# Two graph attentions: the order of TensorE's products in a round, the banks of its transposes, and the start of the second attention

### Which function is being tuned?

```python
x = _layernorm(x + _L0_gnn_ref(x, adj, L0_gnn_W, L0_gnn_a), axis=-1)      # first attention
x = _layernorm(x + _L1_gnn_ref(x, adj, L1_gnn_weight, ...), axis=-1)      # three GRU steps
x = _layernorm(x + _L2_gnn_ref(x, adj, L2_gnn_W, L2_gnn_a), axis=-1)      # second attention
x = _layernorm(x + _L3_gnn_ref(x, adj, L3_gnn_a0, ..., L3_gnn_bias), axis=-1)

def _L2_gnn_ref(h, adj, W, a):          # the first attention is alike, without the elu
    Wh = jnp.einsum('bnd,de->bne', h, W)                 # the features
    a1, a2 = (a[:Dout], a[Dout:])
    e = (Wh @ a1)[:, :, None] + (Wh @ a2)[:, None, :]    # the scores
    e = jax.nn.leaky_relu(e, negative_slope=LEAKY_ALPHA)
    e = jnp.where(adj > 0, e, NEG_INF)
    alpha = jax.nn.softmax(e, axis=-1)
    return jax.nn.elu(jnp.einsum('bij,bjd->bid', alpha, Wh))
```

### What does the change do?

In both attentions the transposed states go to banks 4 and 5 as long as round g // 2 + lag is at most 8, and to 2 and 3 after that. The wait for ScalarE's copies of them moves from the features to the transposed weights. In the second attention the features stand ahead of the scores in TensorE's round, as they did in the first. The first round of the second attention stands ahead of the last step of the GRU's normalisation on TensorE and ScalarE; the transposes of the last four normalised groups move into rounds 1 and 2 of the second attention (`left_over`), through banks 4 and 5, and their normalisation on ScalarE into `second_norm` around round 1.

```diff
--- before.py
+++ after.py
@@ -266,13 +266,20 @@
                     body(i * 2 + h, h, lambda k: True)
             for j in range(last, n + 2):
                 body(j, j % 2, lambda k: j - k < n, lambda u: with_norm(j, u))
-            for j in range(n + 2, n + 5):
-                for u in range(2):
-                    with_norm(j, u)
+
+        def left_over(i):
+
+
+            return [NG - 4 + 2 * (i - 1) + u for u in range(2)] if i in (1, 2) else []
 
         def gru_first(body):
 
             return [lambda j=j: body(j, j, lambda k: k <= j) for j in range(2)]
+
+        def state_bank(g, lag):
+
+
+            return (4 if g // 2 + lag <= PAIRS else 2) + g % 2
 
         def into_gru(first, lag, gru):
 
@@ -412,10 +419,13 @@
             def first_transpose(g):
                 S = G0
                 eng.wait_ge(S["norm"], at(g))
-                eng.wait_ge(S["whev"], min(at(g, -4), ALL))
+                if state_bank(g, 4) >= 4:
+                    eng.wait_ge(S["ptev"], at(g, -4))
+                else:
+                    eng.wait_ge(S["whev"], ALL)
                 eng.wait_ge(S["ht"], at(g, 2))
                 eng.wait_ge(S["th"], at(g, 2))
-                x_transpose(flat(X[:, g]), 2 + g % 2).then_inc(S["tr"], 1)
+                x_transpose(flat(X[:, g]), state_bank(g, 4)).then_inc(S["tr"], 1)
 
             def first_attention(i, live):
                 S = G0
@@ -426,9 +436,6 @@
                     for u in range(2):
                         g = (i - 1) * 2 + u
                         eng.wait_ge(S["whev"], at(g, 2))
-                        if live(4):
-                            eng.wait_ge(S["ht"], at(g, 6))
-                            eng.wait_ge(S["th"], at(g, 6))
                         for b in range(GB):
                             last = pair_product(PS[:, 2 + u, cols(b)], TP[:, g, 0, cols(b)], TP[:, g, 1, cols(b)],
                                                 WR[:, 0, :], WR[:, 1, :])
@@ -449,6 +456,9 @@
                         g = (i - 1) * 2 + u
                         eng.wait_ge(S["exp"], at(g))
                         eng.wait_ge(S["ptev"], at(g, 2))
+                        if live(4):
+                            eng.wait_ge(S["ht"], at(g, 6))
+                            eng.wait_ge(S["th"], at(g, 6))
                         for b in range(GB):
                             last = eng.transpose(PS[:, 4 + u, cols(b)], WK[:, 6 + u, cols(b)], idf[:])
                         last.then_inc(S["pt"], 1)
@@ -463,13 +473,31 @@
 
             def second_attention(i, live):
                 S = G2
+                for u, g in enumerate(left_over(i)):
+                    eng.wait_ge(L1["norm"], at(g))
+                    if i == 2:
+                        eng.wait_ge(S["ptev"], at(u))
+                    x_transpose(flat(X[:, g]), 4 + u).then_inc(L1["tr"], 1)
                 if live(5):
                     for u in range(2):
                         g = (i - 5) * 2 + u
                         eng.wait_ge(S["norm"], at(g))
-                        eng.wait_ge(S["whev"], at(g, -6) if live(2) else ALL)
+                        if state_bank(g, 5) >= 4:
+                            eng.wait_ge(S["ptev"], at(g, -6))
+                        else:
+                            eng.wait_ge(S["whev"], ALL)
                         eng.wait_ge(S["ht"], at(g, 2))
-                        x_transpose(flat(X[:, g]), 2 + u).then_inc(S["tr"], 1)
+                        x_transpose(flat(X[:, g]), state_bank(g, 5)).then_inc(S["tr"], 1)
+                if live(1):
+                    if i == 1:
+                        eng.wait_ge(L1["y"], ALL)
+                        eng.wait_ge(L1["xt"], at(NG - 5))
+                    for u in range(2):
+                        g = (i - 1) * 2 + u
+                        eng.wait_ge(S["whev"], at(g, 2))
+                        for b in range(GB):
+                            last = mm(PS[:, 2 + u, cols(b)], TF(g)[:, cols(b)], VR[:])
+                        last.then_inc(S["wh"], 1)
                 if live(0):
                     for u in range(2):
                         g = i * 2 + u
@@ -480,18 +508,14 @@
                             last = mm(PS[:, u, cols(b)], TF(g)[:, cols(b)], V1[:], start=False)
                         last.then_inc(S["e"], 1)
                 if live(1):
-                    for u in range(2):
-                        g = (i - 1) * 2 + u
-                        eng.wait_ge(S["whev"], at(g, 2))
+                    for g in left_over(i):
+                        eng.wait_ge(L1["xt"], at(g))
+                    for u in range(2):
+                        g = (i - 1) * 2 + u
+                        eng.wait_ge(S["exp"], at(g))
+                        eng.wait_ge(S["ptev"], at(g, 2))
                         if live(5):
                             eng.wait_ge(S["ht"], at(g, 8))
-                        for b in range(GB):
-                            last = mm(PS[:, 2 + u, cols(b)], TF(g)[:, cols(b)], VR[:])
-                        last.then_inc(S["wh"], 1)
-                    for u in range(2):
-                        g = (i - 1) * 2 + u
-                        eng.wait_ge(S["exp"], at(g))
-                        eng.wait_ge(S["ptev"], at(g, 2))
                         for b in range(GB):
                             last = eng.transpose(PS[:, 4 + u, cols(b)], WK[:, 6 + u, cols(b)], idf[:])
                         last.then_inc(S["pt"], 1)
@@ -571,13 +595,13 @@
                 first_attention(i, lambda k: k <= i)
             into_gru(first_attention, 4, gru_start)
             gru_pipelined(eng, gru_round, norm_step, lambda u: first_transpose(NG - 2 + u))
-
-            eng.wait_ge(L1["xt"], ALL)
-
+            eng.wait_ge(L1["xt"], at(1))
+            second_attention(0, lambda k: k <= 0)
+            norm_step(PAIRS - 1, 1, 1, lambda k: k >= 0)
             eng.wait_ge(GR["kq"], ALL)
+            eng.wait_ge(GR["t2"], at(LAYERS * NG - 1))
             mm(PS[:, 7, 0:NG], ones[:], ksum[:]).then_inc(s_ksum, 1)
-
-            for i in range(PAIRS):
+            for i in range(1, PAIRS):
                 second_attention(i, lambda k: k <= i)
 
 
@@ -695,8 +719,8 @@
             def first_state(g):
                 S = G0
                 eng.wait_ge(S["tr"], at(g))
-                copy(HT[:, g, :], PS[:, 2 + g % 2, :]).then_inc(S["ht"], 1)
-                copy(TP[:, g, 0, :], PS[:, 2 + g % 2, :]).then_inc(S["th"], 1)
+                copy(HT[:, g, :], PS[:, state_bank(g, 4), :]).then_inc(S["ht"], 1)
+                copy(TP[:, g, 0, :], PS[:, state_bank(g, 4), :]).then_inc(S["th"], 1)
 
             def first_attention(i, live):
                 S = G0
@@ -729,6 +753,9 @@
 
             def second_attention(i, live):
                 S = G2
+                for u, g in enumerate(left_over(i)):
+                    eng.wait_ge(L1["tr"], at(g))
+                    copy(TF(g), PS[:, 4 + u, :]).then_inc(L1["xt"], 1)
                 if live(2):
                     eng.wait_ge(S["rden"], at(i - 2))
                     for u in range(2):
@@ -744,7 +771,7 @@
                     for u in range(2):
                         g = (i - 5) * 2 + u
                         eng.wait_ge(S["tr"], at(g))
-                        copy(HT[:, g, :], PS[:, 2 + u, :]).then_inc(S["ht"], 1)
+                        copy(HT[:, g, :], PS[:, state_bank(g, 5), :]).then_inc(S["ht"], 1)
                 if live(1):
                     eng.wait_ge(S["rden"], at(i - 1, 1))
                     for u in range(2):
@@ -863,8 +890,23 @@
                                               bias=shift[:, h, k:k + 1], scale=rstd[:, h, k:k + 1])
                     last.then_inc(S["norm"], 1)
 
+            def second_norm(g):
+                p, h, u = g // 2, g // 2 % 2, g % 2
+                eng.wait_ge(L1["shift"], at(p))
+                for b in range(GB):
+                    k = u * GB + b
+                    last = eng.activation(X[:, g, b, :], HT[:, g, cols(b)], ACT.Identity,
+                                          bias=shift[:, h, k:k + 1], scale=rstd[:, h, k:k + 1])
+                last.then_inc(L1["norm"], 1)
+
+            second_attention(0, lambda k: k <= 0)
+            norm_step(PAIRS - 1, 1, 1, lambda k: k >= 0)
+            second_norm(NG - 3)
             eng.preload_act_table(ACT.Exp)
-            for i in range(PAIRS):
+            second_attention(1, lambda k: k <= 1)
+            for u in range(2):
+                second_norm(NG - 2 + u)
+            for i in range(2, PAIRS):
                 second_attention(i, lambda k: k <= i)
 
             def edge_weights(g, scores, weights, used):
@@ -1139,13 +1181,13 @@
             into_gru(first_attention, 2, lambda j: gru_first(gru_round)[j]())
             gru_pipelined(eng, gru_round, norm_step)
 
+            norm_step(PAIRS - 1, 1, 1, lambda k: k >= 0)
             eng.wait_ge(s_ksum, 1)
```

(13 more changed lines are left out.)

### What does the profiler show before the change?

The page is one execution under the profiler, slowest core; times in us unless marked ns, Lnnn a source line. Parts: engine busy times, 40 slices in busy tenths (PEclk is TensorE's granted clock), DMA queues, the critical chain, the costliest instruction groups (busy, mean ns, idle before and its releaser), DMA issues.

```text
span 566.0 us, 10891 instructions
## 1 busy us (share of the span) xinstructions
PE 453.4 (80%) x3131; PEld 309.7 (55%) x3131; DVE 452.2 (80%) x1038; ACT 411.6 (73%) x974; POOL 326.8 (58%) x368
## 2 busy tenths in 40 slices
PE   2768998869989999999999888835998885566751
PEld 1645876754535555545555455423886675556651
DVE  2995798793688898888899898861579999889983
ACT  2893677774778887676666799877698888535885
POOL 1000179789646666666666676761076667756773
PEclk9986999997989999999999999965999999778987
DMA  9950003323333222233210000000000000001223
GB/s 226 294 131 1 1 16 62 64 51 66 68 65 65 56 56 57 56 64 66 56 38 2 1 1 1 1 2 0 1 2 1 1 2 1 1 0 38 76 87 104
DMA packets 79634, 26.58 MB, mean 47 GB/s; under 512 B 53472, under 2 KB 79584, under 8 KB 79584
## 3 DMA queue, kind: packets, MB, share of 16 engines
q1 hardware_dynamic: 78096, 25.25, 20.1%
q10 hardware_dynamic: 1488, 0.72, 0.5%
HBM read 9.18 MB, written 4.19 MB: 24 GB/s over the span
## 4 chain that ended last, share of the span: by engine, by line
PE 33%; DVE 25%; POOL 14%; issue 8%; ACT 8%; POOLq 0%; DVEq 0%; ACTq 0%
PE PS L353 32%; POOL ipow L1245 6%; DVE stats L923 4%; DVE X L949 3%; DVE WK L913 2%; ACT TP L651 2%; POOL WK L1285 2%; POOL WK L1282 2%; DVE WK L1078 2%; ACT WK L862 2%; DVE mdif L928 2%; DVE HT L1098 1%; DVE mdif L913 1%; DVE stats L1130 1%; POOL X L1258 1%
## 5 line engine op out<-in xcount | busy, mean ns | idle before, releaser
L353 PE MATMUL PS<-TP,HW 128*128 (+1 forms) x432 | 111.5, 386 | 12.3 <-DVE WK L913 11.2
L1245 POOL TENSOR_TENSOR ipow<-pvar,half 128x8 f32<-128x8 f32 x32 | 56.7, 1771 | 111.8 <-DVE pvar L913 111.7
L353 PE MATMUL PS<-WK,CW 128*128 128x512 f16 x432 | 110.0, 382 | 0.0
L1282 POOL TENSOR_TENSOR WK<-HT,WK 128x512 f32<-128x512 f32 x48 | 62.2, 1295 | 57.0 <-ACT WK L791 54.8
L651 ACT ACTIVATE WK<-PS 128x512 f32<-128x512 f32 (+1 forms) x128 | 70.6, 594 | 26.2 <-PE PS L353 14.3
L1285 POOL TENSOR_TENSOR WK<-WK 128x512 f32<-128x512 f32 x48 | 74.1, 1545 | 3.8
L1108 DVE TENSOR_TENSOR TP<-HT,TP (+1 forms) x48 | 57.2, 1193 | 18.9 <-ACT TP L651 17.6
L353 PEld LDWEIGHTS PS<-WK,CW 128*128 128x128 f16 (+1 forms) x432 | 42.7, 99 | 52.3 <-issue 2.4
L353 PEld LDWEIGHTS PS<-TP,HW 128*128 128x128 f16 x432 | 40.6, 99 | 53.3 <-DVE TP L1108 12.4
L363 PE MATMUL PS<-idf,X 128*128 128x128 f32 x256 | 45.8, 320 | 22.7 <-ACT X L838 11.2
L812 ACT ACTIVATE WK<-PS,brz 128x512 f32<-128x512 f32 x48 | 32.8, 684 | 33.1 <-PE PS L353 33.1
(11 more groups left out here) (125 smaller groups left out, 1045.1 us busy)
## 6 DMA issues: line engine op xcount, KB each, us to landing
WK<-in_adj_dram SPq DMA_DIRECT2D x16, 256.0 KB, 4.8
X<-in_x_dram SPq DMA_DIRECT2D x16, 256.0 KB, 5.6
out_dram<-WK SPq DMA_DIRECT2D x16, 256.0 KB, 2.3
NP<-TP SPq DMA_TRANSPOSE x48, 3.1
NP<-in_L_gnn_w_ih_dram ACTq DMA_DIRECT2D x1, 192.0 KB, 4.4
NP<-in_L_gnn_w_hh_dram ACTq DMA_DIRECT2D x1, 192.0 KB, 6.0
NP<-in_L_gnn_weight_dram ACTq DMA_DIRECT2D x1, 192.0 KB, 6.8
NP<-in_L_gnn_W_dram ACTq DMA_DIRECT2D x2, 64.0 KB, 3.0
```

Source lines behind the costliest of these rows:

```text
L353: return eng.matmul(o, lhsT, rhs, start=start, stop=stop, skip_group_check=True)
L1245: tt(ipow[:, h, :], pvar[:, h, :], half[:], ALU.pow).then_inc(S["pw"], 1)
L1282: tt(WK[:, 10 + u, :], HT[:, g, :], WK[:, 6 + u, :], ALU.subtract).then_inc(GR["d"], 1)
```

### How fast was the old version?

| | |
|---|---|
| median of 3 runs | 569.67 us (567.18 to 569.84) |
| profiled execution, its own time | 567.84 us |
| its span | 566.0 us |
| TensorE busy | 453.4 us (80%) |
| VectorE busy | 452.2 us (80%) |
| ScalarE busy | 411.6 us (73%) |
| GpSimd busy | 326.8 us (58%) |
| mean granted TensorE clock | 0.929 of full speed |

### Did it help?

Faster: a run takes 1.4% less time than it did.

The median went from 568.97 us to 562.37 us (four runs each; 560.0 to 562.49 after), a ratio of 0.9862 with a 95% interval of 0.9829 to 0.9896. The profiled execution after took 562.38 us with a span of 560.5 us, against 567.84 and 566.0 us before.

What follows compares the result with a forecast made beforehand. TensorE was taken to set the pace in the first attention and fill the second's start, VectorE to set its steady rounds. Savings of 3.5 and about 3.5 us, 7 of 569.67, gave 562.7 us, range 559 to 567.

Steps and rivals of the forecast that it cites:

- the sum: Whole kernel: 3.5 us from the first attention and about 3.5 us from the second's start, 7 us of 569.67.
- First attention: First attention's rounds: TensorE's features lose a 0.83 us wait for ScalarE's copies; five rounds, about 4 us, counted as 3.5.
- Start of the second attention: Start of the second attention: first scores, some 6 us on TensorE, move into idle time ahead; about 3.5 us saved.
- the loss: Second attention's start: last sum and normalisation stand behind the scores, round 2 waits for ScalarE's last two tiles; no separate size.
- The way to the other side: Half-clock scores delay the last normalised tiles some 4 us, blocking TensorE's second round; ends at 573 us; slower had chance 0.06.
- Features ahead of scores: Second attention's steady rounds: features fill TensorE's 1.62 us wait, but VectorE still sets the round; nothing won.

### Why was the prediction right?

The change was forecast to save 7 us, to 562.7 us; it saved 6.6 us, to 562.37 us (from 568.97). The main cause is in two stretches, each of which keeps its gain without the other: the start of the second attention, where the first scores were moved into time in which TensorE idled (4.4 us), and the rounds of the first attention, where TensorE's features no longer wait for ScalarE's copies (3.0 us). Both mechanisms were those of the forecast; that the sum came within 0.4 us is partly luck, as the last point tells.

- **First attention.** The forecast was that TensorE sets the round, that its features lose a wait of 0.83 us, and that five rounds gain it, 3.5 us after a margin. The stretch from the third to the last pair fell from 46.32 to 43.32 us, that is 3.0 us, and with this part alone the kernel took 567.0 us beside 569.75 for the kernel before. The term was 0.5 us too large: three rounds gained, not five, and each 0.97 us. TensorE's own saving is larger, as the features start 0.99 us sooner after the transposes and take 1.50 us instead of 1.81; but VectorE is then the fullest engine (27.62 of 28 us busy, 23.67 before), with TensorE close to it (27.11, 24.56 before).
- **Start of the second attention.** The forecast was that the first scores, some 6 us on TensorE, leave a stretch where TensorE's queue is full (22.50 of 23 us busy) for one where it idles (6.40 of 15 us busy, at half clock), and that part of this is lost again because the last sum and normalisation stand behind them: 3.5 us in all, with no working for the loss. The stretch from the GRU's first statistics to the second attention's first fell from 119.73 to 115.29 us, that is 4.4 us. With the first round put back behind the last tiles the stretch was 119.65 us and the kernel took 567.06 us beside 569.75 for the kernel before. The loss is there, but small: from the GRU's first to its last statistics it took 79.68 us instead of 78.18, so 1.5 us went, and from there to the second attention's first it took 35.61 us instead of 41.55, so 5.9 us came, close to the 6 us of the scores. The term was 0.9 us too small because it took off 2.5 us for the loss. The way to the other side, in which the last tiles come some 4 us later and the kernel ends at 573 us, did not come about: the delay was 1.5 us. The first scores began at half clock (1.91 us for two products of 512 columns) but reached full clock on the way (1.02 us for the next two).
- **Features ahead of scores.** Nothing was forecast, since VectorE is busy for 47.16 of 48 us there. Steady rounds take 11.56 us before and 11.57 us after, and with the scores first again the kernel took 560.87 us, no longer than with the whole change. TensorE's wait of 1.62 us fell to 0.35 us and was worth nothing.
- **What the sum left out.** In the profiled pair the lead is 7.75 us at the last layer's first pair and 5.47 us at its last. TensorE's neighbour products of the last pair ran at half clock after the change (3.78 us for sixteen, 2.05 before), and the last two pairs lay 6.35 us apart instead of 4.32. With added products that nothing reads keeping TensorE busy, the sixteen took 2.05 us and the stretch went from 44.25 to 41.98 us in the profiled run; the kernel took 560.68 us, which the scatter of the runs does not separate from 562.37. The forecast had no term for this; its two errors of size, 0.5 us too much and 0.9 us too little, nearly cancel, and the medians, 6.6 us apart, are nearer to it than the profiled pair, 5.5 us apart.

What stays open is why the clock falls where it does in the last layer. The three profiled runs with the first round ahead and nothing added took 44.25, 43.23 and 44.20 us there, the three without it 41.97, 41.99 and 42.46 us. But the kernel before is not free of slow products: its sixteen of the last pair but one took 3.31 us, while those of its last pair took 2.05 us, where the changed kernel has 3.78. And idle times ahead of the neighbour products are alike (2.44 us before the slow ones at 526.54, 2.41 us before the fast ones at 534.28 of the kernel before). So the rows tell which products the low clock meets and what that costs, and not what makes the difference, nor how often it does, as each kernel was profiled once. The added products are no sure remedy: in the kernel before they left the last sixteen at 2.73 us, and that stretch took 42.66 us.

### What carries over to other kernels?

Where one stage ends with an engine waiting and the next begins with its queue full, moving the first independent work of the next stage ahead pays, as long as what it delays (here the last sum, 1.5 us) is smaller than what it takes off (here 5.9 us). A wait inside a round pays only on the engine that sets the round: the same kind of reordering gave 3.0 us in the first attention, where TensorE set it, and none in the second, where VectorE did. And count a gain at several points of the trace, not at the end alone: here a later stretch at a lower clock hid nearly a third of it (2.28 of 7.75 us).

### What did the runs show of the hardware that was not expected?

VectorE's small subtraction of the statistics, 128 by 8, took about 1.00 us in five rounds of the changed kernel's first attention and 0.17 us in the others. In the round shown it was issued at 100.53 us while two GpSimd operations that had begun at 99.21 us ran for 2.29 us, to 101.50 us, and it ended at 101.53 us. In the kernel before one round has it at 0.97 us and the others at 0.17 us; in the round that answers to this one it came at 102.34 us, after GpSimd had ended. So with the shorter round these two engines met in four rounds more, which makes 3.3 us of busy time on VectorE, of a rise of 2.8 us in all (452.2 to 455.0). The Trainium skill, "SBUF — State Buffer", section "Who interferes with whom", says that a VectorE instruction with two inputs in SBUF contends with a GpSimd instruction that reads SBUF, over a shared pair of ports that works as an exclusive lock. The end 0.03 us after GpSimd's agrees. Whether the round would be shorter still without this, no run shows.

TensorE's clock can cost as much as a part of the change: the granted clock of 0.50 from 544 to 548 us, 1.2 GHz of 2.4, went with sixteen last products that were 1.73 us longer than before, and with six products a round in idle time, 1.46 us at full clock, that stretch took 2.3 us less in the profiled run.
